# Source scores alone broadcast in a four-layer graph kernel: the target score becomes a per-partition scalar of the comparison, six graphs' statistics go to ScalarE, and the engines' orders are rearranged

### What does this kernel compute?

```python
def _layernorm(x, axis=-1, eps=1e-05):
    m = jnp.mean(x, axis=axis, keepdims=True)
    v = jnp.var(x, axis=axis, keepdims=True)
    return (x - m) / jnp.sqrt(v + eps)

# gnn of layers 0, 2, 3 (x: 32 graphs x 256 nodes x 384; 12 heads of 32)
h = jnp.einsum('bnd,ade->bane', feat_in, W)
th = jnp.tanh(h)
attn_src = jnp.einsum('bane,aeo->bano', th, w_src)
attn_dst = jnp.einsum('bane,aeo->bano', th, w_dst)
attn = attn_src + jnp.swapaxes(attn_dst, 2, 3)
attn = jnp.where(attn >= 0, attn, LEAKY_ALPHA * attn)      # LEAKY_ALPHA = 0.2
mask = ~adj[:, None, :, :]
attn = jnp.where(mask, jnp.float32(-999.0), attn)
attn = jax.nn.softmax(attn, axis=-1)
feat_out = jnp.einsum('banm,bame->bane', attn, h) + b
feat_out = jnp.swapaxes(feat_out, 1, 2).reshape(feat_in.shape[0], feat_in.shape[1], -1)
feat_out = jax.nn.elu(feat_out)
gate = jax.nn.sigmoid(feat_in @ H_w.T + H_b)
return gate * feat_out + (1.0 - gate) * feat_in

# gnn of layer 1 (6 heads of 64)
scores = jnp.einsum('bhqd,bhkd->bhqk', q, k) / np.sqrt(HEAD_SIZE)
probs = jax.nn.softmax(scores + bias, axis=-1)             # bias: -9e15 where adj is 0
ctx = jnp.einsum('bhqk,bhkd->bhqd', probs, v)
return ctx @ Wf + bf                                       # heads of ctx side by side

# four layers
x = _layernorm(x + gnn_of_layer(x, adj))
```

### What does the change do?

- `pick` holds, for each head, a 128-column matrix that broadcasts s only. `broadcast_pair` fills one bank with two heads, one matmul of 256 columns each; before, one head took two. The DMAs that wrote the rows of d (`flatten_d`, two for each GAT graph) are gone.
- `weights` compares with -d as a per-partition scalar. Since d belongs to the partition's node, a head now takes two instructions, one for each node tile, of 128x256 each, in place of one of 128x512. `minus_d` is made by 12 more columns in `relative_scores` and one small ScalarE copy in `exp_gd`.
- For six of the 16 graphs (layer 0 graph 0, all four of layer 2, layer 3 graph 0) mean and variance of the layer norm come from four ScalarE activations with accumulation, in place of `bn_stats` and `bn_aggr` on VectorE.
- The order of work on all engines is rearranged in all kinds of steps. Of these the diff below shows `gat_step` on TensorE, ScalarE and VectorE and the head of VectorE's `att_step`; the steps at the ends of layers and the last step are rearranged in the same manner, with nothing added or left out besides the items above.

```diff
-        pick = sb("pick", [P, 2, HEADS, N], f16)
+        sd_of = consts[:, P + KC * HEADS + HEADS + ROWS:P + KC * HEADS + HEADS + ROWS + 3 * HEADS]
...
-        max_mat = sb("max_mat", [P, NT, 2 * HEADS])
+        max_mat = sb("max_mat", [P, NT, 3 * HEADS])
+        minus_d = sb("minus_d", [P, 2, NT, HEADS])
...
+        STATS_BY_SCALAR = ((0, 0), (2, 0), (2, 1), (2, 2), (2, 3), (3, 0))
...
+        def mean_on_scalar(graph):
+
+            nc.scalar.wait_ge(y_ready.sem, y_ready.at(graph))
+            for t in range(NT):
+                last = nc.scalar.activation(passed[:, t, :], y[:, t, :], ACT.Identity, scale=-1.0 / C,
+                                            accum_out=minus_mean[:, t:t + 1])
+            last.then_inc(mean_by_scalar, 1)
+
+        def squares_on_scalar(graph):
+
+            nc.scalar.wait_ge(mean_by_scalar, stats_count(graph))
+            for t in range(NT):
+                last = nc.scalar.activation(passed[:, t, :], y[:, t, :], ACT.Square, bias=minus_mean[:, t:t + 1],
+                                            accum_out=sum_squares[:, t:t + 1])
+            last.then_inc(squares_by_scalar, 1)
 
         def add_eps(graph):
 
-            nc.vector.wait_ge(mv_ready.sem, mv_ready.at(graph))
-            nc.vector.tensor_scalar(var_eps[:, :], mean_var[:, :, 1], EPS / 4 if graph.layer in GATS else EPS, None,
-                                    ALU.add).then_inc(veps_ready.sem, 1)
+            eps = EPS / 4 if graph.layer in GATS else EPS
+            if by_scalar(graph):
+                nc.vector.wait_ge(squares_by_scalar, stats_count(graph))
+                nc.vector.tensor_scalar(var_eps[:, :], sum_squares[:, :], 1.0 / C, eps, ALU.mult, ALU.add)\
+                    .then_inc(veps_ready.sem, 1)
+            else:
+                nc.vector.wait_ge(mv_ready, vector_count(graph))
+                nc.vector.tensor_scalar(var_eps[:, :], mean_var[:, :, 1], eps, None, ALU.add).then_inc(veps_ready.sem, 1)
 
...
+            if by_scalar(graph):
+                nc.vector.tensor_tensor(shift[:, :], minus_mean[:, :], rstd[:, :], ALU.mult).then_inc(shift_ready.sem, 1)
+            else:
+                nc.vector.scalar_tensor_tensor(shift[:, :], mean_var[:, :, 0], -1.0, rstd[:, :], op0=ALU.mult,
+                                               op1=ALU.mult).then_inc(shift_ready.sem, 1)
...
-        def flatten_d(sp, g):
-
-            for i, row in enumerate((HEADS, 32 + HEADS)):
-                if i == 0:
-                    sp.wait_ge(sd_hi_ready.sem, sd_hi_ready.at(g))
-                    if g.layer > 0 or g.s >= 2:
-                        sp.wait_ge(w_ready.sem, w_ready.at(g.before()))
-                else:
-                    sp.wait_ge(parts_ready.sem, parts_ready.at(g))
-                sp.dma_start(pick[64 + i:65 + i, g.p, :, :],
-                             s_parts[row:row + HEADS, g.p, :]).then_inc(d_rows_ready.of(g), 16)
-
...
-                def broadcast_scores(g, h):
-
-                    if h == 0:
+                def broadcast_pair(g, j):
+
+                    if j == 0:
                         pe.wait_ge(parts_ready.sem, parts_ready.at(g))
-                        pe.wait_ge(d_rows_ready.of(g), d_rows_ready.at(g))
-                    if h >= 2:
-                        pe.wait_ge(w_ready.sem, w_ready.at(g, h - 1))
+                    if j >= 2:
+                        pe.wait_ge(w_ready.sem, w_ready.at(g, 2 * j - 2))
                     elif is_gat(g.prev()):
-                        pe.wait_ge(w_ready.sem, w_ready.at(g.prev(), h - 1 + HEADS))
-                    for m in range(NT):
-                        last = nc.tensor.matmul(ps_b[:, h % 2, m * N:(m + 1) * N], pick[:, g.p, h, m * P:(m + 1) * P],
+                        pe.wait_ge(w_ready.sem, w_ready.at(g.prev(), 2 * j - 2 + HEADS))
+                    for i in range(2):
+                        last = nc.tensor.matmul(ps_b[:, j % 2, i * N:(i + 1) * N], pick[:, 2 * j + i, :],
                                                 s_parts[:, g.p, :], start=True, stop=True)
                     last.then_inc(bcast_ready.sem, 1)
 
...
                     project_ahead, queries_ahead = exists(ahead) and is_gat(ahead), exists(ahead) and is_att(ahead)
                     begun = g.layer == 0 and g.begins_layer()
                     if not begun:
-                        broadcast_scores(g, 2)
+                        broadcast_pair(g, 1)
+                    if not begun:
+                        broadcast_pair(g, 2)
                     if exists(n):
                         bias_values(n)
-                    if not begun:
-                        broadcast_scores(g, 3)
                     if exists(n):
                         transpose_th(n)
                     start_half(g, 0)
-                    broadcast_scores(g, 4)
                     sum_head(g, 0)
+                    sum_head(g, 1)
                     if exists(n):
                         scores(n)
                         gate_part(n, 0, 0)
-                    sum_head(g, 1)
                     if exists(n):
                         gate_part(n, 0, 1)
+                    broadcast_pair(g, 3)
+                    if exists(n):
+                        gate_part(n, 0, 2)
                     sum_head(g, 2)
                     if exists(n):
-                        gate_part(n, 0, 2)
-                    broadcast_scores(g, 5)
-                    sum_head(g, 3)
-                    if exists(n):
                         relative_scores(n)
-                    sum_head(g, 4)
-                    broadcast_scores(g, 6)
-                    sum_head(g, 5)
                     if exists(n):
                         gate_part(n, 1, 0)
                         gate_part(n, 1, 1)
-                    broadcast_scores(g, 7)
+                    sum_head(g, 3)
+                    sum_head(g, 4)
+                    sum_head(g, 5)
                     if exists(ahead):
                         pe.wait_ge(gd_ready.sem, gd_ready.at(n))
                         transpose_x(ahead)
                     if exists(n):
                         gate_part(n, 1, 2)
+                    broadcast_pair(g, 4)
                     start_half(g, 1)
-                    broadcast_scores(g, 8)
                     sum_head(g, 6)
-                    broadcast_scores(g, 9)
                     sum_head(g, 7)
+                    broadcast_pair(g, 5)
                     if project_ahead:
                         values_part(ahead, 0, 0)
                         values_part(ahead, 0, 1)
                         values_part(ahead, 0, 2)
                     elif queries_ahead:
                         project_q(ahead, (0,))
-                    broadcast_scores(g, 10)
                     if project_ahead:
                         values_part(ahead, 1, 0)
-                    broadcast_scores(g, 11)
-                    sum_head(g, 8)
                     if project_ahead:
                         values_part(ahead, 1, 1)
                     elif queries_ahead:
                         project_q(ahead, (1,))
                     if exists(n):
-                        broadcast_scores(n, 0)
-                    sum_head(g, 9)
+                        broadcast_pair(n, 0)
+                    sum_head(g, 8)
                     if project_ahead:
                         values_part(ahead, 1, 2)
                     elif queries_ahead:
                         project_q(ahead, (2,))
-                    if exists(n):
-                        broadcast_scores(n, 1)
+                    sum_head(g, 9)
                     sum_head(g, 10)
                     sum_head(g, 11)
...
                 def exp_gd(g):
 
                     act.wait_ge(sd_ready.sem, sd_ready.at(g))
+                    nc.scalar.activation(minus_d[:, g.p], sd_ps[:, :, 2 * HEADS:3 * HEADS], ACT.Copy)\
+                        .then_inc(minus_d_ready.sem, 1)
                     nc.scalar.activation(above[:, :, :], sd_ps[:, :, 0:HEADS], ACT.Relu).then_inc(above_ready.sem, 1)
                     nc.scalar.activation(D[:, :, :], sd_ps[:, :, HEADS:2 * HEADS], ACT.Exp, scale=0.2)\
...
+                    done = is_gat(b) and is_gat(older) and by_scalar(older)
+                    if exists(n):
+                        keep_h(n)
+                        keep_thT(n)
+                        seed_gate(n)
+                    if done:
+                        mean_on_scalar(older)
                     if not exists(n):
                         gate_scale(g)
                         nc.scalar.activation(kept[:, :, :], x[:, g.s], ACT.Copy, bias=1.0).then_inc(end_plus_ready, 1)
                     if exists(n):
-                        keep_h(n)
-                        keep_thT(n)
-                        seed_gate(n)
                         keep_sd_hi(n)
                         if n.layer == 0:
                             negate_adj(n)
+                    if done:
```

(178 more changed lines are left out.)

256 lines of the change are left out of this document (89 added, 167 removed).

### What did one profiled run look like?

The page is one execution under the profiler, slowest core; times in us unless marked ns, Lnnn a source line. Parts: engine busy times, 40 slices in busy tenths (PEclk is TensorE's granted clock), DMA queues, the critical chain, the costliest instruction groups (busy, mean ns, idle before and its releaser), DMA issues.

```text
span 354.9 us, 8475 instructions; the slowest of 8 cores (351.3 to 354.9 us)
## 1 busy us (share of the span) xinstructions
PE 302.7 (85%) x3350; PEld 232.4 (65%) x3350; DVE 275.0 (77%) x610; ACT 208.6 (59%) x357; POOL 198.2 (56%) x159
## 2 busy tenths in 40 slices
PE   5688989988978889989887898899999999998620
PEld 5456777777757567776565566677777778786410
DVE  0854778996886797777966555688898989899995
ACT  2456687682637767867476464567656565664322
POOL 4537687799711650220202304659877685959981
PEclk9899999999999999999999899999999999999855
DMA  7327400040000000000000300000000000001012
GB/s 172 102 72 227 151 3 4 1 136 2 2 1 2 1 2 2 3 2 0 2 2 4 134 0 3 2 1 2 3 3 4 1 3 3 3 4 46 0 39 94
DMA packets 9846, 10.96 MB, mean 31 GB/s; under 512 B 3242, under 2 KB 9680, under 8 KB 9808
## 3 DMA queue, kind: packets, MB, share of 16 engines
q1 hardware_dynamic: 8704, 8.87, 8.3%
q10 hardware_dynamic: 1104, 1.57, 1.5%
HBM read 8.71 MB, written 1.57 MB: 29 GB/s over the span
## 4 chain that ended last, share of the span: by engine, by line
PE 56%; DVE 20%; ACT 8%; issue 8%; POOL 4%; DMA 3%; POOLq 0%; DVEq 0%; SPq 0%; ACTq 0%
PE ps_h L747 7%; PE ps_o L789 6%; PE ps_b L762 6%; PE ps_h L873 5%; PE ps_t L258 5%; PE ps_o L779 4%; PE ps_t L723 4%; DVE buf_a L1571 3%; PE ps_h L250 3%; PE ps_h L252 3%; PE ps_h L251 3%; DVE probsT L1695 3%; DMA x<-in_x 2%; PE ps_b L933 2%; PE ps_o L949 1%
## 5 line engine op out<-in xcount | busy, mean ns | idle before, releaser
L1571 DVE SCALAR_TENSOR_TENSOR buf_a<-ps_b,maskT 128x512 f16<-128x512 f32 x144 | 95.4, 681 | 20.7 <-PE ps_b L762 19.4
L789 PE MATMUL ps_o<-buf_b,buf_a 128*128 128x66 f16 x1152 | 57.0, 194 | 4.9 <-DVE buf_a L1571 4.8
L789 PEld LDWEIGHTS ps_o<-buf_b,buf_a 128*128 128x128 f16 x1152 | 51.7, 98 | 11.1 <-DVE buf_a L1571 5.9
L762 PE MATMUL ps_b<-s_parts,pick 128*128 128x256 f16 x288 | 55.2, 276 | 4.1 <-DVE buf_a L1571 2.5
L289 POOL TENSOR_TENSOR rstd<-var_eps,minus_half 128x2 f32<-128x2 f32 x15 | 10.9, 728 | 65.8 <-DVE var_eps L283 65.5
L2018 POOL TENSOR_TENSOR h_sb<-h_sb,D 128x768 f32<-128x768 f32 x12 | 19.5, 1622 | 35.5 <-ACT b_node L1267 35.5
L527 POOL TENSOR_TENSOR w_lo<-w_stage,w_hi 128x384 f16<-128x384 f32 x24 | 24.8, 1064 | 20.9 <-ACT w_stage L518 20.9
L250 PE MATMUL ps_h<-w_hi,x_hi 128*128 128x384 f16 x96 | 31.3, 327 | 4.0 <-DVE w_lo L486 1.8
L762 PEld LDWEIGHTS ps_b<-s_parts,pick 128*128 128x128 f16 x288 | 24.7, 98 | 14.6 <-DVE buf_a L1571 4.1
L252 PE MATMUL ps_h<-w_hi,x_lo 128*128 128x384 f16 x96 | 31.3, 326 | 0.0
L251 PE MATMUL ps_h<-w_lo,x_hi 128*128 128x384 f16 x96 | 31.3, 326 | 0.0
(11 more groups left out here) (165 smaller groups left out, 825.7 us busy)
## 6 DMA issues: line engine op xcount, KB each, us to landing
out_x<-x SPq DMA_DIRECT2D x8, 192.0 KB, 1.9
x<-in_x SPq DMA_DIRECT2D x3, 384.0 KB, 7.1
w_stage<-in_L_gnn_W SPq DMA_DIRECT2D x2, 576.0 KB, 5.2
w_stage<-in_L_gnn_H_w SPq DMA_DIRECT2D x2, 576.0 KB, 6.1
w_stage<-in_L_gnn_W ACTq DMA_DIRECT2D x3, 192.0 KB, 6.2
w_stage<-in_L_gnn_H_w ACTq DMA_DIRECT2D x1, 576.0 KB, 9.4
w_stage<-in_L_gnn_Wq SPq DMA_DIRECT2D x1, 576.0 KB, 4.4
w_stage<-in_L_gnn_Wk SPq DMA_DIRECT2D x1, 576.0 KB, 9.0
```

What stands on the lines that cost most here:

```text
L762: last = nc.tensor.matmul(ps_b[:, h % 2, m * N:(m + 1) * N], pick[:, g.p, h, m * P:(m + 1) * P], s_parts[:, g.p, :], start=True, stop=True)
L789: last = nc.tensor.matmul(sums[:, t, h % HALF].rearrange("p r e -> p (r e)"), w_att[:, h % NW, m, t * P:(t + 1) * P], vals[g.p][:, r, m, h ...
L1571: nc.vector.scalar_tensor_tensor(w_att[:, h % NW], ps_b[:, h % 2, :].rearrange("p (m n) -> p m n", m=NT), 0.0, maskT[:, g.s], op0=ALU.is_l ...
```

### What were the times without the change?

| | before |
|---|---|
| median of 3 runs | 355.92 us (354.79 to 358.5) |
| the profiled execution | 356.47 us, span 354.9 us on its slowest core |
| span of the eight cores | 351.3 to 354.9 us |
| busy on the slowest core | PE 302.7 (85%), DVE 275.0 (77%), ACT 208.6 (59%), POOL 198.2 (56%) |
| chain that ended last | PE 56%, DVE 20%, ACT 8%, issue 8%, POOL 4%, DMA 3% |

### What did the forecast say?

TensorE was taken to bound the kernel, VectorE close behind and the limit after the change. Savings of 5 us (210 to 330 us), 1 at best (50 to 92), 1 to 2 (attention) and 1 (DMA, end) made about 9: 347 us, range 338 to 358.

### Did it help?

New time over old: 0.9564, so faster.

The kernel after takes 341.56 us (median of 4 runs, 340.98 to 342.25) against 357.21 us of the kernel before measured with it (354.79 to 359.4): a ratio of 0.9564, 95% interval 0.9491 to 0.9637, or 15.6 us less. In a few executions of some kernels one die ran at a lower clock and the time was 24 to 34 us longer (two of ten with the new form alone, for one); all ratios here leave these out. The profiled execution took 342.25 us, with a span of 340.4 us on its slowest core.

What follows compares the result with a forecast made beforehand.

Steps and rivals of the forecast that it cites:

- the mechanism of the GAT steps: In GAT steps TensorE bounds with VectorE close behind; the change relieves TensorE and VectorE becomes the limit, 5 us less from 210 to 330 us.
- TensorE saves 1.3 us a step by half of the broadcasts: GAT steps on TensorE: half of the broadcasts go, saving 0.11 us a head and 1.3 us a step of 12 heads.
- VectorE pays 24 us for the split comparison: GAT steps on VectorE: two instructions a head, 0.16 us more a head, 1.9 us a step, 24 us over 144 heads.
- The statistics give back 1.4 us for each of six graphs: Statistics moved from VectorE to ScalarE were to save VectorE an estimated 1.4 us for each of six graphs.
- VectorE becomes the limit and runs at about 95%: From 210 to 330 us VectorE, at 109 us of work, was to run at about 95%: 115 us, 5 less.
- Handing over heads in pairs, up to four ahead: On VectorE, heads handed over in pairs should take much of the 19.4 us in which it waited for broadcasts.
- The step that failed: In the attention stage, its work kept and TensorE busy 80.30 of 90 us, the new order may give 1 to 2 us.
- Layer 0 was forecast to gain 1 us: From 50 to 92 us VectorE was to come to about 39 of 42 us: 1 us less at best.
- The end was forecast, with the missing DMA, to gain 1 us: The missing DMA of d and the end of the kernel together may give 1 us.
- The way to the other side: VectorE gets no denser, still waiting for ScalarE's late high parts: 6 us more, 362 us; slower by over 1% had chance 0.17.

### Why the time fell by 15.6 us where 9 were forecast

The forecast was 347 us with a range of 338 to 358, and 341.56 us was measured. The direction and the mechanism of the GAT steps were right; the term of one stretch was far too small, and four smaller ones were off.

**The main cause.** The gain has two parts, and neither comes from one piece of the change.

- 6 to 7.4 us come from the two steps that lead from the attention layer into layer 2, by their new order on top of the new form of the comparison. Of the new form and this order, the kernel with both and nothing else took 350.12 us, with the form alone 356.26, with the order alone 355.94, where medians of 355.7 to 357.4 us were measured for the kernel before. With everything new but this order it took 348.98 us, 7.4 more than the 341.56 of the kernel after. With the old order TensorE was idle 7.0 us in the two steps, at waits for small steps of the other engines; with the new order it was idle 1.4 us.
- The rest of the way from 350.12 to 341.56 us, 8.6 us, is the ScalarE statistics and the other orders. With the statistics alone put back on VectorE the kernel took 347.42 us, so they are worth 5.9 us of it and the other orders about 2.7 us (350.12 less 347.42). In three steps of layer 3 VectorE had 3.08 us less work by them and the steps took 3.22 us less, since with the new comparison VectorE is the full engine of a GAT step. What the statistics would be worth with the old comparison, where TensorE is the full engine, no run measured.

**TensorE saves 1.3 us a step by half of the broadcasts: right.** All broadcasts fell from 55.2 to 27.8 us, and over three steps of layer 3 TensorE's busy time went from 50.04 to 46.06 us, 1.3 a step. With every broadcast issued twice the time was 347.44 us: this relief is worth 5.9 us. Worths that are measured by taking one piece away overlap (7.4, 5.9 and 5.9 us here) and don't add up to the 15.6.

**VectorE pays 24 us for the split comparison: right in size.** It was reckoned from a 128x256 row of 421 ns as 0.16 us a head. One instruction measured 472 ns, but two in a row overlap; the group went from 95.4 to 119.5 us, which is 24.1 us over 144 heads, 0.167 us a head. As instructions overlap with those of other groups too, VectorE's busy time over three steps of layer 3 rose by less with the new form alone, from 44.91 to 50.05 us, 0.143 us for each of 36 heads. The Trainium skill, "VectorE: DVE Perf Modes", in the section on the TRN2 errata, puts the fixed term of a VectorE instruction, measured there on a copy in SBUF, at about 150 cycles and says that many small tiles pay SBUF latency each time. By its 0.96 GHz that is an estimate of 0.156 us for one more instruction a head; the 0.143 and 0.167 us of this case lie on both sides of it.

**The statistics give back 1.4 us for each of six graphs: too much.** With them back on VectorE its busy time was 290.3 us instead of 285.1, 0.9 us a graph. That the time followed it one to one was right.

**VectorE becomes the limit and runs at about 95%: right, a little low.** Over three steps of layer 3 it was busy 47.89 of 48.79 us, 98%. The stretch from the third graph of layer 2 to the last tanh was forecast with the 120 us around it to gain 5 us; its five steps gained 3.7 us (84.4 to 80.7). With the form alone the same five steps took 85.4 us: in all kernels measured here but the old form under the new orders, three GAT steps were as long as the fuller of the two engines was busy, plus 2% to 4%. By the form alone the fuller engine's work rises from 50.0 us (TensorE) to 50.1 us (VectorE) over three steps; only the statistics moved away bring it down to 47.9.

**Handing over heads in pairs, up to four ahead, takes much of the 19.4 us in which VectorE waited for broadcasts: right, with a part due to TensorE's relief.** 1.3 us are left, and VectorE's idle time before all comparisons went from 20.7 to 5.0 us. With every broadcast issued twice, so that TensorE was full again, it was 10.4 us, 2.0 of them for broadcasts. The Trainium skill, "Perfetto Trace Analysis", section "Matmuls", advises to rotate matmul groups through PSUM banks, so that the draining of one overlaps with the next. Both kernels rotate through two banks, and before VectorE still waited 19.4 us; what the runs add is that the orders must fit what a bank holds. With one head a bank under the orders made for two, TensorE waited 45.1 us for VectorE and the kernel took 402.97 us.

**The step that failed: that from the attention stage up to 210 us the new order may give 1 to 2 us.** The steps between the attention layer and layer 2 had no term of their own. The sum took its windows at 100 to 190 and from 210 us on; the first cut these steps and left 190 to 210 us out, where TensorE was idle 3.7 us. From the first to the third tanh of layer 2 the slowest core took 48.7 us before and 37.9 after, 10.8 of the 14.5 us between the two profiled spans. 1.8 of the 10.8 us are a lower granted clock (0.96) on that one core of the run before: the other seven had 1.00 and took 46.8 to 47.3 us, with TensorE busy 40.15 of 46.89 us on one of them, against 36.59 of 37.94 us after. So the change took 9.0 us off at an equal clock. The new form alone brought the two steps to 45.2 us, the form with their new order to 37.8.

**The attention stage itself gave 1.4 us, as forecast, where the clock stayed up, and nothing on the slowest core.** At a clock of 1.00 it took 95.9 us before (seven of eight cores) and 94.5 after (one core). The other seven cores after had 0.96 to 0.98 and took 95.9 to 97.4 us; on the slowest TensorE had stood 2.5 us and then ran at 1.2 GHz for 6 us. The prediction had no term for that. The 94.5 us rest on a single core.

**Layer 0 was forecast to gain 1 us, and gained 2.5** (65.1 to 62.6). With the form alone it took 65.9 us and with all but the statistics 63.1, so the gain is that of the new orders. **The end was forecast, with the missing DMA, to gain 1 us, and lost 1.8** (44.2 to 46.0). With the form alone the end is 46.5 us: at the end VectorE is the fullest engine, busy 39.55 of 44.2 us before and TensorE 23.88, and the last 12 heads' split comparisons come to an estimated 2.0 us (12 x 0.167). That they are the cause fits these numbers, but no run took them out alone.

**The way to the other side**, in which VectorE's added work comes through because VectorE gets no denser, did not come: its waits before comparisons fell with the form alone too, from 20.7 to 8.0 us. But its added work did come through in the full steps: with the form alone their time rose by 1 us over five, and the kernel gained 0.6 us in all, not the 9 forecast for the whole change. It took the statistics and the order of the entry to turn the trade of one full engine for another into a gain.

### What carries over to other kernels?

When two engines are nearly full, taking work from one and giving it to the other gains nothing until the second is relieved too: add up both engines over one step after the change, take the larger, and count each further saving on that engine one to one. A deeper hand-over is worth little in an order written for the shallow one, and an order written for the deep one can be harmful to the shallow one, so the two have to be judged together. Give the steps between stages a term of their own: where an engine that is full elsewhere is idle for 7 us in two steps, more can be won than in all the full steps (here 9.0 us against 2.5 in layer 0 and 3.7 in five later steps). And compare such a stretch at an equal granted clock, core by core, before giving a number to its cause.

### What did the runs show of the hardware?

- A ScalarE activation with accumulation comes as two instructions, the activation (516 or 598 ns for 128x384) and a separate read of the accumulator of 186 ns, which overlaps with its neighbours. Over three steps, with the statistics of one graph in each, they cost ScalarE 6.2 us of busy time and saved VectorE 3.1, so 2.1 us against 1.0 us a graph; they were worth moving all the same, as ScalarE had the room.

```profile
L301 ACT ACTIVATE passed<-y x12: 507/516/526, 65.7 to 299.4; 128x384 f16<-128x384 f32 x12
L301 ACT ACTIVATION_READ_ACCUMULATOR passed<-y x12: 185/187/188, 66.2 to 299.8; 128x1 f32 x12
```

These are ScalarE's instructions for the mean in the kernel after (minimum, median and maximum in ns, first and last start).

- Comparisons in a row on VectorE overlap: twelve of 472 ns each fill 5.01 us, one every 0.42 us.

```profile
258.12 5.01 DVE L1597 SCALAR_TENSOR_TENSOR buf_a<-ps_b,minus_d,maskT 128x256 f16<-128x256 f32 x12
```

- TensorE's granted clock fell to 0.50 (1.2 GHz) for some us behind a wait of TensorE of 2 to 3 us: behind 2.5 us in the attention layer of the kernel after, behind 2.9 us in the entry with the old form in the new order. It did not do so behind every such wait: core 7 of the kernel after waited the same 2.5 us at the same matmul and kept 1.00. On core 3:

```profile
98.00:104.00 6.00, 5.27 (x36) 3.59 (x37) 4.67 (x19) 3.12 (x6) 0.68 (x1) 0.50 0.00 0
```
